# Rotation tables, five weight pieces and one bias row: three edits in a two-layer attention and expert kernel

## The chip, the cores and the metric

The kernel runs on one core of a Trainium2 chip. The time is device microseconds of one execution, from several runs: 1812.05 us in the median of 3 runs (1810.89 to 1814.98). One further execution was profiled; its rows are what this document reads. Engines are named as in the profile: PE is TensorE (PEld its weight loads), DVE is VectorE, ACT is ScalarE, POOL is GpSimd, SP is the engine that issues most DMAs.

## The reference

Two layers work on x, 64 sequences of 64 tokens of width 256, so 4096 tokens, which the kernel cuts into NT = 32 tiles of 128. Each layer is a gated cross attention followed by a gated mixture of experts.

```python
x = x + tanh(g_xattn[0]) * L0_xattn(layernorm(x), ctx, ...)   # 16 heads of 128, 4 key/value heads
x = x + tanh(g_ffn[0])   * L0_ffn(layernorm(x), ...)          # 8 experts, top 2, silu(x w0) * (x w1), then wo
x = x + tanh(g_xattn[1]) * L1_xattn(layernorm(x), ctx, ...)   # 16 heads of 16
x = x + tanh(g_ffn[1])   * L1_ffn(layernorm(x), ...)          # 12 experts, top 2, with a capacity

# in L0_xattn: queries and keys are rotated by tables of cos and sin of position times frequency
freqs = pos[:, None, :, None] * inv_freq
emb = concatenate((freqs, freqs), axis=-1)
return x * cos(emb) + rotate_half(x) * sin(emb)

# in L1_xattn: the last projection has a bias
delta = nan_clean(ctx @ Wo.T + bo)
```

## The kernel before

The kernel is five programs, one behind the other, with all engines meeting between them: `attention0`, `route0`, `experts0`, `attention1`, `experts1`. Each engine has its own stream of instructions, written out by hand; within a stream the order is fixed, and engines wait for each other on semaphores. Most products of f32 data are made as three f16 products: a number is split into a high f16 part (scaled by 64 for weights) and a low f16 part, the rest; the sum is hi*hi + hi*lo + lo*hi.

**attention0.** First a start: weights of layer 0 are loaded in pieces of 128 x 1024 through six staging slots, ACT makes the high part (`high_only`, L163), DVE the low part (`low_scaled`, L169), and tile 0 is projected. Then `iteration(t, p, c)` runs for each step, with three tiles in flight: tile t is normalized, projected (L540), rotated (L803, L804) and turned (L597); tile p = t-1 goes through the softmax (`maximum`, `exponentials` L1014, `normalize`, `turn_P` L630, `weigh_v` L645, `low_out` L843); tile c = t-2 goes through the output projection (L655). `iteration(1, 0, None)` is written out; 30 more run in a loop (on PE as 15 turns of two), and the last ones are written out again. PE's order inside an iteration is fixed: output projection of c, `x_turn`, `turn_P(p, 0)`, k0, k1, q2, ..., `move_rq` (L607). PSUM banks are shared by turns: the product v1 goes into the bank of q0 and so waits until DVE has rotated q0 and ACT has squared it (L985); q3 follows q2 in the same way.

**The rotation tables** (`RopeTables`). cos and sin of position times frequency for all 32 tiles are made in five parts: part 0 for tiles 0 and 1, part 1 for tiles 2 to 9, part 2 for 10 to 17, part 3 for 18 to 25, part 4 for 26 to 31. For each, DVE reduces the angles in seven steps (`reduce`, L96 to L102, 128 x 1024 elements for parts 1 to 3, 768 for part 4), ACT takes two sines (`sines`, L112 to L115: Abs, Sin, Sin), and SP stores the part in DRAM (`store`, L120), from where each tile's rows are loaded again (`raw`, L356 to L359). All parts share one set of buffers. Parts 2 to 4 are made behind one another between the start and `iteration(1, 0, None)`, on DVE, ACT and SP alike; then ACT takes tanh of a gate (L1114), for which DVE waits (`ac_const`), and the iterations begin.

**route0** finds each token's experts (DVE, one-hot matrices; PE counts and builds an index, `pick` L1310) and at the same time splits the 24 weight pieces of layer 0's experts. ACT makes the high part (L163). The low part is made on PE: `remainder` multiplies the f32 piece by 64 times the identity (L1300) and subtracts the high part (L1303) in PSUM, and ACT copies it out (`low`, L1272). SP loads piece n into its slot once the low part of piece n-6 is made (L150). PE's order: remainder 0, the counts, remainders 1 to 6, then 16 picks with a remainder behind every second, then the other remainders. DVE ends with the expert numbers, `dest` (L1250) and three small operations for the weights (L1253 to L1255). Then all engines meet, and `experts0` begins with a turn of rows (L1416).

**attention1** runs `iteration(g, odd)` with up to eleven tiles in flight, one per turn. On PE: `turn_y`, `turn_context`, `query_key`, `route`, `result`, `weigh`, `turn_x`, `weigh`, `value`, `scores`. `result(t)` (L1836, L1838) first multiplies a row of ones (`row1`, 1 x 128, f32) by the bias `bo` (1 x 256, f32), so that every row of the PSUM tile holds the bias, and then adds the two f32 products of the output projection:

```python
pe.matmul(fin[:, D:2 * D], row1[:, :], k1.bo[:, :], start=True, stop=False)
for h in range(DC):
    i = pe.matmul(fin[:, D:2 * D], cxT[:, h, :], k1.wo[:, h, :], start=False, stop=(h == DC - 1))
```

Before its loop, POOL sets constants (L1675 to L1681) and fetches the rows of tile 0 (L1703), and DVE prepares constants one by one (L2032 to L2041, each waiting for the one before).

Of the kernel before, what the change touches and what calls it, by code (L numbers as in the profile page):

```python
# [13 lines left out]
P = 128  # L14
D = 256
# [32 lines left out]
class RopeTables:  # L48
# [33 lines left out]
    def reduce(self, dve, k):  # L82

        def chain(instruction):
            self.steps += 1
            instruction.then_inc(self.step, 1)
            dve.wait_ge(self.step, self.steps)
# [5 lines left out]
        if k:  # L93

            dve.wait_ge(self.made, 3 * k)
        chain(dve.tensor_tensor(y, self.pos_f[:, part, :].broadcast_to(shape), self.freq[:, :, :].broadcast_to(shape),  # L96
                                ALU.mult))
        chain(dve.tensor_scalar(r, y, 1.0 / TWO_PI, ROUND, ALU.mult, ALU.add))
        chain(dve.tensor_scalar(r, r, -ROUND, None, ALU.add))
        for pi in (PI_A, PI_B, PI_C):  # L100
            chain(dve.scalar_tensor_tensor(out=y, in0=r, scalar=-pi, in1=y, op0=ALU.mult, op1=ALU.add))
        dve.tensor_scalar(y, y, -3.1415925, 3.1415925, ALU.max, ALU.min).then_inc(self.reduced, 1)  # L102
# [75 lines left out]
def attention0(nc, NT, a, rope_dram, context_dram, wq, wk, wv, wo, weights, later, constants, const_done, ident, X, y1, logits):  # L178
# [21 lines left out]
    with ExitStack() as ctx:  # L200
# [105 lines left out]
        K, QK, QKV, ALL = 1, 5, 6, 10  # L306
        kv_out = sem("kv_out")
# [3 lines left out]
        def _(sp):  # L311
# [65 lines left out]
            for k in range(2, len(rope.parts)):  # L377
                rope.store(sp, k)
            load(2)
            sp.wait_ge(rope.stored, 16 * len(rope.parts))  # L380
            with sp.Fori(0, NT - 3) as c:
                store(c)
                load_res(c + 1)
                load(c + 3)
# [377 lines left out]
        def _(dve):  # L762
# [109 lines left out]
            def iteration(t, p, c):  # L872
# [77 lines left out]
        def _(act):  # L950
# [86 lines left out]
            def iteration(t, p, c):  # L1037
# [73 lines left out]
            for k in range(2, len(rope.parts)):  # L1111
                rope.sines(act, k)
# [6 lines left out]
            with act.Fori(0, NT - 2) as c:  # L1119
                iteration(c + 2, c + 1, c)  # L1120
# [17 lines left out]
def top2(dve, chain, values, order, hot, best, t, m):  # L1138
# [4 lines left out]
    for slot in range(2):  # L1143
# [5 lines left out]
        if slot == 0:  # L1149
            chain(dve.scalar_tensor_tensor(out=values, in0=hot[:, 0, :, :], scalar=-1e30, in1=values, op0=ALU.mult,  # L1150
                                           op1=ALU.add))


def route0(nc, NT, J, logits, consts, dest, weight, expert, index, weights, ident, y1, rows, rows_in):
# [3 lines left out]
    with ExitStack() as ctx:  # L1158
# [28 lines left out]
        dv_step, dv_hot, pe_count, dv_pick, pe_pick, ac_const, pe_rest = map(  # L1187
            sem, ("dv_step", "dv_hot", "pe_count", "dv_pick", "pe_pick", "ac_const", "pe_rest"))
        HOT, DIFF, INDEX = 1, 2, 3
        CONST, EXP = 2, 3  # L1190
        split = WeightSplit(nc, ctx, "split_b", weights, 6)
        N, R = len(split.pieces), B // 4
        block = ctx.enter_context(nc.Block())
# [3 lines left out]
        def _(dve):  # L1197
# [51 lines left out]
            chain(dve.tensor_copy(expert[:, :], expf[:, :]))  # L1249
            chain(dve.tensor_copy(dest[:, :, :].rearrange("p k t -> p (k t)"), rowf[:, :]))  # L1250
# [14 lines left out]
        def _(act):  # L1265
# [3 lines left out]
            def low(n):  # L1269

                act.wait_ge(pe_rest, n + 1)
                act.activation(split.pieces[n][2], rest[n % 2][:, :], ACT.Copy).then_inc(split.low_made, 1)  # L1272

            for n in range(N):
                split.high_only(act, n, n + 1)
                if n >= 1:
# [4 lines left out]
            low(N - 1)  # L1281

        @block.sync
        def _(sp):
            split.load(sp)

        @block.tensor
        def _(pe):
            pe.wait_ge(ac_const, CONST)

            def remainder(i):
                n = i
# [21 lines left out]
            M = N  # L1314
# [229 lines left out]

class Constants1:


    def __init__(self, nc, stack, NT, a):
# [5 lines left out]
        self.bo = sb("bo", [1, D])  # L1554
# [8 lines left out]
                      (self.bk[:, :], a["a1_bk"]), (self.bv[:, :], a["a1_bv"]), (self.bo[:, :], a["a1_bo"]),  # L1563
# [13 lines left out]
def attention1(nc, NT, k1, consts, X, sorted0, context_dram, dest, weight, wq, wk, wv, router, ident, tgates, logits,  # L1577
# [5 lines left out]
    with ExitStack() as ctx:  # L1583
# [11 lines left out]
        row1 = sb("row1", [1, P])  # L1595
# [78 lines left out]
        def _(pool):  # L1674
            pool.memset(half_neg[:, :], -0.5).then_inc(p_const, 1)  # L1675
            pool.memset(eps[:, :], EPS_LN).then_inc(p_const, 1)
            pool.memset(row1[:, :], 1.0).then_inc(p_const, 1)
            pool.memset(vz[:, :, :, :], 0.0).then_inc(p_const, 1)
            pool.wait_ge(p_const, 4)
            for j in range(2):  # L1680
# [66 lines left out]
            pool.wait_ge(p_const, 6)  # L1747
# [3 lines left out]
        def _(pe):  # L1751
            pe.wait_ge(k1.landed, k1.LOADED)
            pe.wait_ge(p_const, 6)
# [126 lines left out]
        def _(dve):  # L1880
# [159 lines left out]
            for h in range(DC):  # L2040
                chain(dve.tensor_scalar(key_bias[:, h, :], consts["pair"][:, :], k1.bk[:, h:h + 1], None, ALU.mult))  # L2041
            walk(dve, iteration)

        @block.scalar
        def _(act):
# [3 lines left out]
            act.wait_ge(p_const, 6)  # L2049
# [383 lines left out]
def layout(i, NT=32):  # L2433
# [29 lines left out]
        "a1_bv": columns(i["L1_xattn_bv"]), "a1_bo": np.asarray(i["L1_xattn_bo"]).reshape(1, D),  # L2463
# [22 lines left out]
```

## Time and profile before

| | us |
|---|---|
| median of 3 runs | 1812.05 |
| lowest and highest | 1810.89, 1814.98 |
| profiled execution, its own time | 1812.1 |
| its span, first to last instruction | 1810.3 |
| PE busy in the span | 1690.6 (93%) |
| DVE busy | 1245.4 (69%) |
| ACT busy | 1080.8 (60%) |
| POOL busy | 894.7 (49%) |
| TensorE clock granted, mean | 0.969 |

A timeline row gives start, duration, engine, line, operation, what it writes and reads, how many instructions of a kind are merged in it, and in brackets how long the engine was idle before it and what ended that. Lines are those of the kernel before. An engine that is not the bottleneck may be idle at no cost. Of the granted clock, 1.00 is 2.4 GHz and 0.50 is 1.2 GHz.

### The profile page before, as it was taken

The numbers are of one execution on the slowest core, as the hardware profiler recorded it, in microseconds if no ns is written. First come the engines' busy times: TensorE is split into PE (matmuls) and PEld (weight loads), VectorE is DVE, ScalarE is ACT, GpSimd is POOL, SyncE is SP. The second block draws the span as 40 slices with busy tenths as digits, with TensorE's granted clock in tenths as the row PEclk, the third lists the DMA queues.
The fourth block names the chain that finished last, engine by engine and source line by source line (L and its number), as shares of the span: only waits on it lengthen the run. The fifth ranks groups of instructions, "written<-read, shape, count | busy, mean of one in ns | idle before, by whom it ended". The sixth has DMA issues, their size and how long they took to land. (4 is left out here: it accounts for less than half of the span.)

```text
span 1810.3 us, 46671 instructions
## 1 busy us (share of the span) xinstructions
PE 1690.6 (93%) x13736; PEld 1249.0 (69%) x13736; DVE 1245.4 (69%) x2674; ACT 1080.8 (60%) x3186; POOL 894.7 (49%) x1270
## 2 busy tenths in 40 slices
PE   3199999999999999999997999999998799999799
PEld 1177777777777777777776546666665688888477
DVE  6577777877778777787775824444444577877666
ACT  4476777767777677776775553333332466667343
POOL 4166767767677676776762012222220566665100
PEclk8599999999999999999999999999999799999899
DMA  5110110101101011010120631111111211111011
GB/s 184 67 31 20 38 31 25 38 19 38 33 24 38 19 38 33 23 38 19 38 63 10 209 116 58 59 59 59 59 59 42 60 45 52 43 48 34 1 33 62
DMA packets 108570, 88.85 MB, mean 49 GB/s; under 512 B 48113, under 2 KB 98930, under 8 KB 108498
## 3 DMA queue, kind: packets, MB, share of 16 engines
q1 hardware_dynamic: 102018, 70.14, 13.1%
q0 software_dynamic: 6480, 17.70, 3.6%
q8 instruction: 51, 0.84, 0.2%
q14 instruction: 21, 0.17, 0.0%
HBM read 61.70 MB, written 26.08 MB: 48 GB/s over the span
## 5 line engine op out<-in xcount | busy, mean ns | idle before, releaser
L1014 ACT ACTIVATE score<-score,nb,rqT 128x128 f32<-128x128 f32 x512 | 224.0, 449 | 1.3 <-DVE nb L826 1.3
L1388 POOL DMA_INDIRECT e_rows<-y,index x67 | 63.3, 944 | 256.8 <-PE e_turn_x L1416 256.8
L439 POOL TENSOR_TENSOR q<-q 128x512 f32<-128x512 f32 x128 | 159.1, 1274 | 21.0 <-DVE q L804 20.9
L843 DVE TENSOR_TENSOR attnT_lo<-outp,attnT_hi 128x512 f16<-128x512 f32 x128 | 87.7, 685 | 105.3 <-ACT attnT_hi L1028 105.3
L1492 ACT ACTIVATE e_iThi<-e_turn_i 128x512 f16<-128x512 f32 x71 | 42.4, 597 | 170.0 <-PE e_turn_i L1424 170.0
L655 PE MATMUL outp<-wo_hi,attnT_hi 128*128 128x256 f16 x512 | 140.6, 275 | 1.4 <-DVE attnT_lo L843 1.4
L655 PE MATMUL outp<-wo_lo,attnT_hi 128*128 128x256 f16 x512 | 140.3, 274 | 0.0
L655 PE MATMUL outp<-wo_hi,attnT_lo 128*128 128x256 f16 x512 | 140.2, 274 | 0.0
L622 PE MATMUL score<-kT,qT 128*128 128x128 f32 x1024 | 135.8, 276 | 0.0
L645 PE MATMUL outp<-PT,v 128*128 128x256 f32 x512 | 131.9, 380 | 3.8 <-DVE attnT_lo L843 3.8
L622 PEld LDWEIGHTS score<-kT,qT 128*128 128x128 f32 x1024 | 127.6, 193 | 1.7
L1014 ACT ACTIVATION_READ_ACCUMULATOR score<-score,nb,rqT 128x1 f32 x512 | 115.0, 225 | 0.0
L979 ACT ACTIVATE proj<-proj 128x128 f32<-128x128 f32 x256 | 69.2, 271 | 76.4 <-DVE k L804 72.7
L1432 PE MATMUL e_up<-e_w_hi,e_xThi 128*128 x284 | 108.2, 381 | 1.1 <-DVE e_xTlo L1511 1.1
L1432 PE MATMUL e_up<-e_w_lo,e_xThi 128*128 x284 | 108.3, 381 | 0.0
L1432 PE MATMUL e_up<-e_w_hi,e_xTlo 128*128 x284 | 108.1, 381 | 0.0
L465 POOL TENSOR_TENSOR rq<-rq,half_neg 128x8 f32<-128x8 f32 x64 | 105.0, 1641 | 5.0
L540 PE MATMUL proj<-wq_hi,kv_hi 128*128 128x512 f16 x256 | 98.3, 384 | 9.4 <-DVE wq_lo L169 6.9
L439 POOL TENSOR_TENSOR k<-k 128x512 f32<-128x512 f32 x64 | 84.3, 1317 | 42.2 <-DVE k L804 42.2
L1703 POOL DMA_INDIRECT a_rows<-sorted,a_now x64 | 63.7, 995 | 79.4 <-DVE X L1897 68.8
L645 PEld LDWEIGHTS outp<-PT,v 128*128 128x128 f32 x512 | 89.8, 191 | 15.3 <-ACT PT L1022 2.9
L540 PE MATMUL proj<-wq_hi,kv_lo 128*128 128x512 f16 x256 | 98.2, 384 | 0.0
(328 smaller groups left out, 5396.3 us busy)
## 6 DMA issues: line engine op xcount, KB each, us to landing
sorted<-e_result SPq DMA_DIRECT2D x71, 128.0 KB, 1.7
split_b_stage<-in_e_w SPq DMA_DIRECT2D x16, 512.0 KB, 4.4
raw<-rope_tables SPq DMA_DIRECT2D x192, 32.0 KB, 2.0
xt<-in_x SPq DMA_DIRECT2D x32, 128.0 KB, 2.3
ctx<-in_ctxT SPq DMA_DIRECT2D x32, 128.0 KB, 2.2
xres<-in_x SPq DMA_DIRECT2D x32, 128.0 KB, 2.1
y<-yn SPq DMA_DIRECT2D x32, 128.0 KB, 1.7
split_b_stage<-in_e_wo SPq DMA_DIRECT2D x8, 512.0 KB, 3.8
```

The costliest lines, as they stand in the source:

```text
L439: pool.tensor_tensor(y, y, z, ALU.add).then_inc(po_add, 1)
L465: pool.tensor_tensor(rq[:, part], rq[:, part], half_neg[:, part], ALU.pow).then_inc(po_r, 1)
L540: i = pe.matmul(out, left(c, a), right(c, b), start=(n == 0), stop=(n == len(steps) - 1))
L622: i = pe.matmul(score[w % 2][:, m * P:(m + 1) * P], qT[:, b, h:h + 2, :], kT[:, b, h // GROUP, :], start=True, stop=True)
L645: i = pe.matmul(outp[:, k * 256:(k + 1) * 256], v[:, b, g * HD0:(g + 1) * HD0], PT[:, w % 2, 2 * k:2 * k + 2, :], start=True, stop=True)
L655: i = pe.matmul(outp[:, 0:D], attnT[a][:, h, :, :], wo[b][:, h * D:(h + 1) * D], start=(h == 0 and a == b), stop=(h == H0 - 1 and a == 1))
L843: dve.tensor_tensor(attnT[1][:, part, w // 2, :], outp[:, :].rearrange("p (h s) -> p h s", h=2 * GROUP), attnT[0][:, part, w // 2, :], ALU ...
L979: i = act.activation(y, y, ACT.Square, accum_out=ssk[:, n * KV0 + h:n * KV0 + h + 1])
L1014: i = act.activation(part, part, ACT.Exp, bias=nb[:, w % 2, m:m + 1], scale=rqT[:, w // 2, pair:pair + 1], accum_out=es[:, w % 2, m:m + 1])
L1388: pool.indirect_dma_start(rows[:, t % SLOTS, :], None, y1, bass.IndirectOffsetOnAxis(ap=index[:, t:t + 1], axis=0)).then_inc(rows_in[t % S ...
L1432: i = pe.matmul(bank[:, 0:width], left[a][:, k, c * P:(c + 1) * P], right[b][:, bass.ds(e * (chunks * width) + c * width, width)], start=( ...
L1703: pool.indirect_dma_start(rows[:, k, :], None, sorted0, bass.IndirectOffsetOnAxis(ap=now[:, k:k + 1], axis=0)).then_inc(rows_in[k], 16)
```

## The change

Three edits.

1. **Tables inside the iterations.** `reduce` is cut into seven steps (`reduce_step`). The first nine turns of attention 0's loop (c = 0 to 8, `TABLED` = 9) are written out on DVE, ACT and SP; the loop runs the other 21. Parts 2, 3 and 4 take three turns each: DVE makes steps 0 to 3 in the first and 4 to 6 in the second, at four places of the iteration (before `normalize(p, 0)`, before `low_out(p, 2)`, and two before `low_out(p, 3)`); ACT takes the sines in the third, behind `turned_P(p, 0)`; SP stores the part at the end of the turn after that. The three blocks between the start and `iteration(1, 0, None)` are gone. PE's and POOL's streams stay.
2. **Five low parts from DVE.** Pieces 15, 17, 19, 21 and 23 leave PE's remainders and ACT's copies; DVE makes them as scale-and-subtract, behind the expert numbers and ahead of `dest` and the weights. SP's load of pieces 21 and 23 waits for DVE's pieces 15 and 17.
3. **The bias in f16.** `bo` becomes a 64 x 256 f16 tile, its high part in rows 0 to 31 and 2048 times its low part in rows 32 to 63; `row1` becomes 64 x 128 f16, zero but for a one in row 0 and 1/2048 in row 32. One f16 product gives the bias. DVE makes the two parts in three more steps of its constants, POOL sets two more rows with a wait each, PE waits for DVE's constants too.

```diff
-    def reduce(self, dve, k):
+    STEPS = 7
+    def reduce_step(self, dve, k, step):
...
+        if step == 0:
+            if k:
+                dve.wait_ge(self.made, 3 * k)
+            i = dve.tensor_tensor(y, ...pos_f..., ...freq..., ALU.mult)
+        else:
+            dve.wait_ge(self.step, self.steps)
+        if step == 1:
+            i = dve.tensor_scalar(r, y, 1.0 / TWO_PI, ROUND, ALU.mult, ALU.add)
+        if step == 2:
+            i = dve.tensor_scalar(r, r, -ROUND, None, ALU.add)
+        if 3 <= step <= 5:
+            i = dve.scalar_tensor_tensor(out=y, in0=r, scalar=-pi, in1=y, op0=ALU.mult, op1=ALU.add)
+        if step == 6:
+            dve.tensor_scalar(y, y, -3.1415925, 3.1415925, ALU.max, ALU.min).then_inc(self.reduced, 1)
...
+        EVERY = 3
+        TABLED = EVERY * (len(rope.parts) - 2)
# SP of attention0
             load(1)
-            for k in range(2, len(rope.parts)):
-                rope.store(sp, k)
+            sp.wait_ge(rope.stored, 32)
             load(2)
+            for c in range(TABLED + 1):
+                store(c)
+                load_res(c + 1)
+                load(c + 3)
+                part = c // EVERY + 1
+                if c and c % EVERY == 0 and part < len(rope.parts):
+                    rope.store(sp, part)
...
# DVE's iteration
                 if p is not None:
                     maximum(p, 1)
+                    table(0)
                     normalize(p, 0)
...
+                    table(1)
                     low_out(p, 2)
...
+                    table(2)
+                    table(3)
                     low_out(p, 3)
# DVE's stream
-            for k in range(2, len(rope.parts)):
-                rope.reduce(dve, k)
             dve.wait_ge(ac_const, 2)
             iteration(1, 0, None)
-            with dve.Fori(0, NT - 2) as c:
+            for c in range(TABLED):
+                part = c // EVERY + 2
+                iteration(c + 2, c + 1, c, part if c % EVERY < 2 and part < len(rope.parts) else None, 4 * (c % EVERY))
+            with dve.Fori(TABLED, NT - 2) as c:
                 iteration(c + 2, c + 1, c)
# ACT's iteration
                     turned_P(p, 0)
+                if part is not None:
+                    rope.sines(act, part)
# route0
+class TurnedSplit(WeightSplit):
+    FROM = 14
+    def by_dve(self, n):
+        return n > self.FROM and n % 2 == 1
+    def low_dve(self, dve, dv_low):
+        for n, (_, high, low) in enumerate(self.pieces):
+            if self.by_dve(n):
+                dve.wait_ge(self.high_made, n + 1)
+                dve.scalar_tensor_tensor(out=low, in0=self.slot(n), scalar=WSCALE, in1=high, op0=ALU.mult,
+                                         op1=ALU.subtract).then_inc(dv_low, 1)
...
             chain(dve.tensor_copy(expert[:, :], expf[:, :]))
+            split.low_dve(dve, dv_low)
             chain(dve.tensor_copy(dest[:, :, :].rearrange("p k t -> p (k t)"), rowf[:, :]))
...
# attention1
-        row1 = sb("row1", [1, P])
+        row1 = sb("row1", [2 * LOW_AT, P], F16)
+        bo = sb("bo_parts", [2 * LOW_AT, D], F16)
...
-                pe.matmul(fin[:, D:2 * D], row1[:, :], k1.bo[:, :], start=True, stop=False)
+                pe.matmul(fin[:, D:2 * D], row1[:, :], bo[:, :], start=True, stop=False)
...
+            chain(dve.tensor_copy(bo[:, :], k1.bo[:, :]))
+            chain(dve.tensor_tensor(k1.bo[low, :], k1.bo[low, :], bo[low, :], ALU.subtract))
+            chain(dve.tensor_scalar(bo[low, :], k1.bo[low, :], LOW_SCALE, None, ALU.mult))
             walk(dve, iteration)
```

## Rows read from the trace of the kernel before

**Rows 1.** Timeline, PE, the first product of iteration 1.
```profile
88.19 0.66 PE L532 MATMUL turnA<-ident,xn 128*128 128x128 f32 x2 [36.86 <-DVE xn L778]
```
**Rows 2.** Timeline, DVE, table steps of part 2 and the begin of iteration 1.
```profile
55.37 1.22 DVE L96 TENSOR_TENSOR angle<-pos_f,freq 128x1024 f32<-128x1024 f32 x1
56.62 0.69 DVE L98 TENSOR_SCALAR turns<-angle 128x1024 f32<-128x1024 f32 x1
...
58.08 3.74 DVE L101 SCALAR_TENSOR_TENSOR angle<-turns,angle 128x1024 f32<-128x1024 f32 x3
...
85.98 0.43 DVE L770 BATCH_NORM_STATS2 stats<-xt 128x6 f32<-128x256 f32 x1 [4.32 <-ACT tgate L1117]
```
**Rows 3.** Timeline, ACT, from the start's end to the gate.
```profile
53.90 0.18 ACT L1006 ACTIVATE rqT<-turnA 128x16 f32<-128x16 f32 x1
62.58 1.06 ACT L112 ACTIVATE turns<-angle 128x1024 f32<-128x1024 f32 x1 [8.50 <-DVE angle L102]
...
84.12 1.28 ACT L1114 ACT_TABLE_LOAD   x1
```
**Rows 4.** Windows: length, then busy PE, PEld, DVE, ACT, POOL; clock, DMA share, GB/s.
```profile
371.00:933.00 562.00, 562.00 (x3976) 427.96 (x3975) 437.13 (x855) 416.46 (x1437) 403.77 (x537) 1.00 0.13 33
1072.00:1075.80 3.80, 3.80 (x12) 1.67 (x11) 0.42 (x1) 1.26 (x3) 0.76 (x1) 0.56 0.47 121
```
**Rows 5.** Timeline, ACT, route0: low part 14, high part 16, low part 23.
```profile
1048.69 1.02 ACT L1272 ACTIVATE e_w_lo<-r_rest 128x1024 f16<-128x1024 f32 x1 [1.97 <-PE r_rest L1303]
1049.61 1.05 ACT L163 ACTIVATE e_wo_hi<-split_b_stage 128x1024 f16<-128x1024 f32 x1
...
1068.02 1.02 ACT L1272 ACTIVATE e_wo_lo<-r_rest 128x1024 f16<-128x1024 f32 x1 [1.12 <-PE r_rest L1303]
```
**Rows 6.** Timeline, PE, the first product of experts0.
```profile
1070.26 0.41 PE L1416 MATMUL e_turn_x<-ident,e_rows 128*128 128x128 f32 x2 [2.27 <-DVEq L1507]
```
**Rows 7.** Timeline, PE, attention1: the bias and the projection behind it.
```profile
1547.68 0.69 PE L1836 MATMUL a_fin<-a_bo,a_row 1*128 1x256 f32 x2
1548.30 1.13 PE L1838 MATMUL a_fin<-a_wo,a_cxT 128*128 128x256 f32 x4
```
**Rows 8.** Timeline, DVE, one iteration: the idle times at the four places.
```profile
401.11 0.18 DVE L832 RECIPROCAL er<-es 128x4 f32<-128x4 f32 x1 [0.83 <-ACT score L1014]
...
421.02 0.69 DVE L843 TENSOR_TENSOR attnT_lo<-outp,attnT_hi 128x512 f16<-128x512 f32 x1 [1.52 <-ACT attnT_hi L1028]
...
424.58 0.69 DVE L843 TENSOR_TENSOR attnT_lo<-outp,attnT_hi 128x512 f16<-128x512 f32 x1 [1.74 <-ACT attnT_hi L1028]
```
**Rows 9.** Timeline, POOL, in the start, beside DVE's low parts.
```profile
45.48 1.18 POOL L463 TENSOR_TENSOR rq<-ssq,eps_q 128x8 f32<-128x8 f32 x1
```
**Rows 10.** Timeline, POOL, the end of one iteration.
```profile
394.67 0.20 POOL L463 TENSOR_TENSOR rq<-ssq,eps_q 128x8 f32<-128x8 f32 x1 [1.30 <-DVE ssq L812]
394.95 1.64 POOL L465 TENSOR_TENSOR rq<-rq,half_neg 128x8 f32<-128x8 f32 x1
```
**Rows 11.** Timeline, PE, the same iteration: v1 and the move of rq.
```profile
388.04 0.38 PE L540 MATMUL proj<-wv_hi,kv_hi 128*128 128x512 f16 x1
388.25 0.38 PE L540 MATMUL proj<-wv_lo,kv_hi 128*128 128x512 f16 x1
...
397.30 0.41 PE L607 MATMUL turnA<-rq,ident 128*64 128x8 f32 x8
```
**Rows 12.** Timeline, ACT, the same iteration: squares of k0; squares of q0.
```profile
378.70 0.26 ACT L979 ACTIVATE proj<-proj 128x128 f32<-128x128 f32 x1 [2.31 <-DVE k L804]
...
386.22 1.13 ACT L985 ACTIVATE sq<-proj 128x512 f32<-128x512 f32 x2
```
**Rows 13.** Timeline, DVE, route0, the first operation behind the expert numbers.
```profile
1047.95 0.35 DVE L1250 CAST dest<-r_rowf 128x64 int32<-128x64 f32 x1
```
**Rows 14.** Timeline, DVE, attention1: its first row, and a wait in a later tile.
```profile
1406.99 0.48 DVE L1897 SCALAR_TENSOR_TENSOR X<-a_rows,a_share,X 128x256 f32<-128x256 f32 x1 [1.36 <-DMA a_rows<-sorted,a_now]
...
1551.93 0.26 DVE L1935 RECIPROCAL a_total<-a_outp 128x16 f32<-128x16 f32 x1 [0.69 <-PE a_outp L1822]
```

More of the change, by code:

```diff
@@ L92, in reduce @@
         y, r = self.angle[:, 0:n, :], self.turns[:, 0:n, :]
[L93 to L102, printed above, removed]
+        if step == 0:
+            if k:
+                dve.wait_ge(self.made, 3 * k)
+            i = dve.tensor_tensor(y, self.pos_f[:, part, :].broadcast_to(shape), self.freq[:, :, :].broadcast_to(shape),
+                                  ALU.mult)
+        else:
[5 more added lines that the diff above has]
+        if 3 <= step <= 5:
+            pi = (PI_A, PI_B, PI_C)[step - 3]
+            i = dve.scalar_tensor_tensor(out=y, in0=r, scalar=-pi, in1=y, op0=ALU.mult, op1=ALU.add)
+        if step == 6:
+            dve.tensor_scalar(y, y, -3.1415925, 3.1415925, ALU.max, ALU.min).then_inc(self.reduced, 1)
+        else:
+            i.then_inc(self.step, 1)
+            self.steps += 1
+    def reduce(self, dve, k):
+        for step in range(self.STEPS):
+            self.reduce_step(dve, k, step)
     def sines(self, act, k):
@@ L376, in _ @@
             load(1)
-            for k in range(2, len(rope.parts)):
-                rope.store(sp, k)
+            sp.wait_ge(rope.stored, 32)
             load(2)
+            for c in range(TABLED + 1):
[5 more added lines that the diff above has]
+                    rope.store(sp, part)
+                if c % 8 == 6 and c // 8 + 3 <= len(rope.parts):
+                    sp.wait_ge(rope.stored, 16 * (c // 8 + 3))
             sp.wait_ge(rope.stored, 16 * len(rope.parts))
-            with sp.Fori(0, NT - 3) as c:
+            with sp.Fori(TABLED + 1, NT - 3) as c:
                 store(c)
@@ L870, in keep_logits, with iteration, table @@
                                   ALU.mult).then_inc(dv_gate, 1)
-            def iteration(t, p, c):
+            def iteration(t, p, c, part=None, first=0):
+                def table(k):
+                    if part is not None and first + k < rope.STEPS:
+                        rope.reduce_step(dve, part, first + k)
                 if t is not None:
@@ L1035, in turned_y, with iteration @@
                 act.activation(ynT[:, :], turnA[:, 0:D], ACT.Copy).then_inc(ac_yT, 1)
-            def iteration(t, p, c):
+            def iteration(t, p, c, part=None):
                 if t is not None:
@@ L1110, in _ @@
             moved_rq(0)
-            for k in range(2, len(rope.parts)):
-                rope.sines(act, k)
             act.wait_ge(const_in, 16 * 9)
@@ L1118, in _ @@
             iteration(1, 0, None)
-            with act.Fori(0, NT - 2) as c:
+            for c in range(TABLED):
+                part = c // EVERY + 2
+                iteration(c + 2, c + 1, c, part if c % EVERY == 2 and part < len(rope.parts) else None)
+            with act.Fori(TABLED, NT - 2) as c:
                 iteration(c + 2, c + 1, c)
@@ L1151, in top2, with turn, load_both @@
                                            op1=ALU.add))
+class TurnedSplit(WeightSplit):
+    FROM = 14
+    def by_dve(self, n):
+        return n > self.FROM and n % 2 == 1
+    def turn(self, n):
+        return sum(self.by_dve(k) == self.by_dve(n) for k in range(n))
+    def load_both(self, sp, dv_low):
+        for n, (src, _, _) in enumerate(self.pieces):
+            m = n - self.SLOTS
+            if m >= 0:
+                sp.wait_ge(dv_low if self.by_dve(m) else self.low_made, self.turn(m) + 1)
+            sp.dma_start(self.slot(n), src).then_inc(self.loaded[n % self.SLOTS], 16)
+    def low_dve(self, dve, dv_low):
[4 more added lines that the diff above has]
+                                         op1=ALU.subtract).then_inc(dv_low, 1)
 def route0(nc, NT, J, logits, consts, dest, weight, expert, index, weights, ident, y1, rows, rows_in):
@@ L1186, in route0 @@
         minus = sb("r0_minus", [P, P], F16)
-        dv_step, dv_hot, pe_count, dv_pick, pe_pick, ac_const, pe_rest = map(
-            sem, ("dv_step", "dv_hot", "pe_count", "dv_pick", "pe_pick", "ac_const", "pe_rest"))
+        dv_step, dv_hot, pe_count, dv_pick, pe_pick, ac_const, pe_rest, dv_low = map(
+            sem, ("dv_step", "dv_hot", "pe_count", "dv_pick", "pe_pick", "ac_const", "pe_rest", "dv_low"))
         HOT, DIFF, INDEX = 1, 2, 3
         CONST, EXP = 2, 3
-        split = WeightSplit(nc, ctx, "split_b", weights, 6)
+        split = TurnedSplit(nc, ctx, "split_b", weights, 6)
         N, R = len(split.pieces), B // 4
+        turned = [n for n in range(N) if not split.by_dve(n)]
         block = ctx.enter_context(nc.Block())
@@ L1269, in low @@
             def low(n):
-                act.wait_ge(pe_rest, n + 1)
-                act.activation(split.pieces[n][2], rest[n % 2][:, :], ACT.Copy).then_inc(split.low_made, 1)
+                i = split.turn(n)
+                act.wait_ge(pe_rest, i + 1)
+                act.activation(split.pieces[n][2], rest[i % 2][:, :], ACT.Copy).then_inc(split.low_made, 1)
             for n in range(N):
                 split.high_only(act, n, n + 1)
-                if n >= 1:
+                if n >= 1 and not split.by_dve(n - 1):
                     low(n - 1)
@@ L1280, in _ @@
                     act.activation(diff[:, :], diff[:, :], ACT.Exp).then_inc(ac_const, 1)
-            low(N - 1)
+            if not split.by_dve(N - 1):
+                low(N - 1)
         @block.sync
         def _(sp):
-            split.load(sp)
+            split.load_both(sp, dv_low)
         @block.tensor
@@ L1312, in pick @@
                 i.then_inc(pe_pick, 1)
-            M = N
+            M = len(turned)
             FIRST = 7
@@ L1542 @@
 SCALE1 = HD1**-0.5
+LOW_AT = 32
+LOW_SCALE = 2048.0
 class Constants1:
```

26 lines of the change are left out of this document (14 added, 12 removed).

## The prediction, made before the change was run

> **What bounds the kernel now.** The profiled execution took 1812.1 us (span 1810.3), the median of the three timed runs is 1812.05, so the sum below is made against 1812.1 and needs no correction. About 0.2% (3.6 us) is what a measurement of this kernel can tell from no change.
>
> I read the busy shares first: PE 93%, far above the others, so most stages should be a chain of PE work, and an edit pays where it takes PE's work or PE's idle time away. Then the timeline of PE for its idle times, then the other engines at those places. The first thing to see is a hole: PE stands idle for 36.86 us before the first product of iteration 1 at 88.19 [rows 1]. From 55.37 on DVE makes table steps, and then waits for ACT's gate until 85.98 [rows 2]; ACT does sines and loads the gate's function table only at 84.12 [rows 3]. Behind the hole the windows show some twenty iterations of attention 0 with PE busy for 562.00 of 562 us at clock 1.00, so 28 us each [rows 4]; DVE, ACT and POOL have about a quarter of their time free, in known places. In route0 low part 14 begins at 1048.69 and low part 23 at 1068.02: nine remainders in 19.33 us, 2.15 each, and ACT waits for PE before each [rows 5]. In attention1 PE is likewise nearly always busy, some 8.3 us for each tile, of which the bias takes 0.62 [rows 7].
>
> **Tables: what is gained.** DVE is free at 55.37, ACT at 54.08 (53.90 + 0.18). Without the three blocks the table load begins at 54.08 instead of 84.12, Tanh and its scaling follow as before, and DVE begins iteration 1 at 85.98 - 30.04 = 55.94. The tile's loads have landed by then. **-30.0.** PE's idle time shrinks from 36.86 to 6.8 us; what it waits for next is still tile 1's normalization, only earlier. It has been idle long enough to restart at the lower clock as now, so I book no difference for that.
>
> **Tables: what they cost inside, ACT.** In three iterations (c = 2, 5, 8) ACT takes the sines behind `turned_P(p, 0)`. Three operations of 1.06, each begun 0.10 before the one before ends [rows 3, 5], are 2.98; with one table load of 1.28 [rows 3] that is 4.26, into an idle time of 2.31 [rows 12]. The squares of k0 come 1.95 late; the return to the exponentials' table is another load of 1.28, so ACT is 3.2 late at the squares of q0. Now these end at about 386.8 (the first of a pair that begins at 386.22) [rows 12], then at 390.0; PE wants the bank for v1 at 388.04 [rows 11]. PE stands for 2.0 us, three times: **+6.0.** The ends: ACT takes back idle time elsewhere and PE stands 1.0 each time, or the delay comes again at q3 and the whole lag less the slack at the next wait is paid, 4.4. I take 2.0, as v1's slack is the row nearest to the place.
>
> The trace shows a table load at 84.12 that takes 1.28 [rows 3]. The Trainium skill (ScalarE: Activation LUTs, What ACT_TABLE_LOAD costs) puts a switch of sets at some 2.7 us, since a drain of the engine goes with the load. By that rule the two switches would make ACT 2.8 later still, each of the three iterations would pay 4.8 instead of 2.0, and the sum would be 8.4 higher; the trace has no such drain at the gate, so I keep 1.28.
>
> **Tables: DVE and POOL.** The steps go to four places. Step 0 or 4 (1.22, 1.25) goes in front of `normalize`, into an idle time of 0.83 [rows 2, 8]: DVE is 0.4 late, and PE needs the result about 1 us after it is made, so nothing. Steps 1 and 5 (0.69, 1.25) fit into 1.52 [rows 8]. Steps 2 and 3 together (1.94) meet 1.74 [rows 8]; the low part behind them is 0.2 late and has slack. Their true cost is on POOL: there the root of the sums is taken while DVE runs these steps. Beside DVE's two-input steps a 128x8 POOL operation took 1.18 [rows 9], in the iterations it takes 0.20 [rows 10]. If POOL only runs when DVE's steps are done, its power (1.64 from 394.95, so ended at 396.59) ends 1.8 later, at 398.4, and PE's move of rq is due at 397.30 [rows 10, 11]: 1.15 in each of c = 0, 3, 6. In c = 1, 4, 7 only step 6 (0.69) stands there, against 0.7 of slack: 0.1. Sum **+3.75**; the ends are 0 (POOL isn't held) and 5.8 (the whole 1.94, three times). SP's three stores of a part stand at the end of turns 3, 6 and 9, and part 2 is first read by the load of tile 10 in turn 7, some 110 us later (parts 3 and 4 later still), so neither the stores nor SP's waits for them cost anything.
>
> Tables in all: -30.0 + 6.0 + 3.75 = **-20.25**, from -30 + 3 = -27 to -30 + 13.2 + 5.8 = -11.
>
> **Low parts from DVE.** PE loses five remainders (5 x 2.15 = 10.7), but then ACT sets the end. From 1049.61 it has eight high parts at 0.95 (1.05 less the overlap of 0.10) and the low parts 16, 18, 20, 22 at 0.92 [rows 5]: the last ends at 1061.1 instead of 1069.04. DVE ends later: high part 23 has seven high and three low parts before it, so ends at 1049.61 + 6.65 + 2.76 + 1.05 = 1060.1; DVE's scale-and-subtract is one of the size of L101, 3.74 / 3 = 1.25 [rows 2], to 1061.3; then come `dest` and the three small operations, which now take 1.18 from 1047.95 [rows 13], and did lie beside other work. End at 1062.6 with a semaphore's delay: **-6.4.** Ends: -8.0 if ACT decides; -2.3 if PE's gaps of 0.7 there bring the clock down, as four of its remainders would take twice as long. Pieces 21 and 23 are freed by DVE at 1049.2 and 1052.9 and wanted at 1056.2 and 1059.0; a load takes 4.4 or less, so they come in time. If they didn't, each us late counts in full.
>
> **The bias.** One f16 product of 256 columns instead of f32 in two passes. Products of 512 columns follow each other every 0.21 us (388.04, 388.25) [rows 11]; half of that is 0.11, the ends are 0.11 and 0.22. The pair takes 0.62 (1547.68 to 1548.30) [rows 7]. I take 0.15, so 0.47 each. About 30 of the 32 tiles run with PE as the bound: -14.1. POOL's two more constants, each with a wait, are two 128-element operations ahead of the first fetch of rows, +0.4; DVE's three more steps (some 1.1 in all) end before the first rows, for which it waits 1.36 [rows 14]. **-13.7**, from -16 to -8, as DVE, too, has only 0.69 to spare at its reciprocal [rows 14].
>
> **Sum.** -20.25 - 6.4 - 13.7 = -40.35; 1812.1 - 40.35 = **1771.7 us**. The ends of the unknown costs about it: 1766 to 1777 if they don't all go one way.
>
> **The rivals.** *Attention1 is held by DVE or POOL (0.12).* DVE waits only 0.69 for PE in a tile; if the chain through DVE, not PE, sets the turn, the bias gives 0 to 3 and the time is 1783. Against it: PE's nearly full row. *Table work costs double (0.12).* The squares' lag comes again at q3 and POOL's hold at a second place: 20 instead of 9.75, 1782. *Table work costs little (0.13).* POOL isn't held and ACT takes its lag back: 2 to 3 instead of 9.75, 1764. *The tail of route0 runs at the lower clock or waits for its loads (0.05):* 1776. *A table switch is dearer in the middle of work (0.02):* ACT stops for as long again as the load, so twice 1.28 more in each of three iterations, 7.7 in all: 1779. The page named above has this as its rule. *The blocks leave, but the start isn't earlier (0.02)*, since something else is late, a load or the gate's constants: then the two other edits and the 9.75 inside the iterations are left, 1802. *Slower (0.02):* behind PE's idle 2.27 at the start of experts0 the clock fell to 0.56 for 3.8 us [rows 4, 6]; a stall of 2.0 inside the iterations could do so, too. As it fell, it cost 1.7, which three times is 5 and belongs to the double cost. But stalls that recur in each of the nine iterations could keep it at 1.2 GHz: a stretch of L us costs L / 2, and from 88 us on (9.8 in each) the whole gain of 40.35 is gone; at 10.5 in each it would be 1819. Against it stands the 3.8.
>
> **How the numbers follow.** The forecast as worked out has 0.52, the rivals 0.12, 0.12, 0.13, 0.05, 0.02, 0.02 and 0.02. The range from 1763 to 1784 takes in the forecast with its bounds and the first five rivals but for their outer parts. Faster 0.96, within 0.2% 0.02, slower 0.02.
>
> **What would show it.** Right: DVE's first statistics of tile 1 near 56 and PE's first product of iteration 1 near 58; the first nine turns of the loop 28 as now, with +1.15 (c = 0, 3, 6, PE waiting for POOL before the move of rq), +0.1, and +2.0 (c = 2, 5, 8, PE waiting for ACT before v1, two table loads in each); DVE's last weight operation the last work of route0, 6.4 nearer to the last pick; one short bias record per tile, tiles 0.47 shorter. Wrong: PE's waits at other places, a granted clock under 1.00 inside the nine turns, ACT or SP last in route0, tiles of attention1 as long as now with a wait for DVE in place of the bias.

## The result beside the prediction

The changed kernel takes 1767.39 us in the median (1764.53 to 1767.90), the kernel before beside it 1811.47: a ratio of 0.975, 95% interval 0.9733 to 0.9767, or 44 us less. Forecast were 1771.7, so 40.35 less, with 1763 to 1784 as the range. The profiled execution of the changed kernel has a span of 1765.1 us, against 1810.3 before: 45.2 less, which can be laid out by stage, by the start of products on PE. Between experts0 and attention1 the table is cut at the last group of products of experts0 (1398.10 before, 1367.44 after).

| stage, us | before | changed | difference | forecast |
|---|---|---|---|---|
| to the first product of iteration 1 | 88.19 | 58.10 | -30.09 | -30.0 |
| iteration 1 | 30.96 | 30.52 | -0.44 | 0 |
| the turns c = 0 to 8 | 254.16 | 262.21 | +8.05 | +9.75 |
| the other turns, to the first remainder of route0 | 625.97 | 624.49 | -1.48 | 0 |
| route0, to the first product of experts0 | 70.98 | 64.43 | -6.55 | -6.4 |
| experts0, to its last group of products | 327.84 | 327.69 | -0.15 | 0 |
| from there to the first bias of attention1 | 34.90 | 35.40 | +0.50 | +0.4 |
| attention1, first to last bias | 250.37 | 235.75 | -14.62 | -14.1 |
| the rest | 126.93 | 126.50 | -0.43 | 0 |

### The profile page after: what moved, and what is told of

Its sections match the earlier page's. It is cut to its first block and busy times, and to the rows that moved or that the text cites. A ratio compares the mean times of both kernels' runs of the same rounds, so it can differ in the third digit from the quotient of the medians.

```text
span 1765.1 us, 45643 instructions
## 1 busy us (share of the span) xinstructions
PE 1664.3 (94%) x13674; PEld 1235.4 (70%) x13674; DVE 1253.3 (71%) x2682; ACT 1082.6 (61%) x3187; POOL 911.7 (52%) x1272
## 5 line engine op out<-in xcount | busy, mean ns | idle before, releaser
L564 PE MATMUL proj<-wq_lo,kv_hi 128*128 128x512 f16 x256 | 98.2, 384 | 0.0
```

Source lines behind the costliest of these rows:

```text
L564: i = pe.matmul(out, left(c, a), right(c, b), start=(n == 0), stop=(n == len(steps) - 1))
```

## The profile after

**The start** (timeline of PE: start, duration, line, and in brackets the idle time and what ended it).

```profile
58.10 0.66 PE L556 MATMUL turnA<-ident,xn 128*128 128x128 f32 x2 [6.84 <-DVE xn L802]
```

This is the answer to [rows 1]: the idle 36.86 is 6.84, and it still ends with the normalized tile. Forecast were 58.15 and 6.8.

**The turns.** Each turn begins on PE with the two products `turnA<-ident,xn`, so the distance of two such rows is the length of a turn. From c = 0 on:

```profile
88.62 0.38 PE L556 MATMUL turnA<-ident,xn 128*128 128x128 f32 x2
...
117.57 0.38 PE L556 MATMUL turnA<-ident,xn 128*128 128x128 f32 x2
...
145.82 0.38 PE L556 MATMUL turnA<-ident,xn 128*128 128x128 f32 x2
...
176.31 0.38 PE L556 MATMUL turnA<-ident,xn 128*128 128x128 f32 x2
```

28.95, 28.25 and 30.49: the first turn of a part loses 0.71 against 28.24, the second nothing, the third 2.25. All nine are 28.95, 28.24, 30.50, 29.12, 28.24, 30.50, 28.56, 28.24, 29.86, and every turn behind them 28.24. The last part has 768 instead of 1024 elements a step, hence 0.32 and 1.62.

**Where the third turn loses it** (timelines of ACT and PE, c = 2).

```profile
148.74 1.08 ACT L125 ACTIVATE turns<-angle 128x1024 f32<-128x1024 f32 x1
149.83 1.28 ACT L126 ACT_TABLE_LOAD   x1
151.13 1.06 ACT L126 ACTIVATE table<-angle 128x1024 f32<-128x1024 f32 x1
152.09 1.13 ACT L128 ACTIVATE table<-turns,half_pi 128x1024 f32<-128x1024 f32 x1
153.13 0.26 ACT L1014 ACTIVATE proj<-proj 128x128 f32<-128x128 f32 x1
...
157.21 1.28 ACT L1049 ACT_TABLE_LOAD   x1
158.51 0.43 ACT L1049 ACTIVATE score<-score,nb,rqT 128x128 f32<-128x128 f32 x1
```
```profile
156.86 0.38 PE L564 MATMUL proj<-wq_hi,kv_hi 128*128 128x512 f16 x1 [0.43 <-ACT sq L1020]
...
162.77 0.38 PE L564 MATMUL proj<-wv_hi,kv_hi 128*128 128x512 f16 x1 [1.50 <-ACT sq L1020]
```

The idle 2.31 of [rows 12] is filled, a second load stands before the exponentials, and v1 waits 1.50 for the squares of q0, as foreseen. A wait of 0.43 at a product of q, for the squares made before, comes first; it was not foreseen.

**Where the first turn loses it** (timelines of DVE, POOL and PE, c = 0).

```profile
109.79 0.68 DVE L103 TENSOR_SCALAR turns<-turns 128x1024 f32<-128x1024 f32 x1
110.51 1.22 DVE L106 SCALAR_TENSOR_TENSOR angle<-turns,angle 128x1024 f32<-128x1024 f32 x1
```
```profile
109.95 0.58 POOL L487 TENSOR_TENSOR rq<-ssq,eps_q 128x8 f32<-128x8 f32 x1 [0.92 <-DVE ssq L836]
110.61 2.62 POOL L489 TENSOR_TENSOR rq<-rq,half_neg 128x8 f32<-128x8 f32 x1
```
```profile
113.29 0.41 PE L631 MATMUL turnA<-rq,ident 128*64 128x8 f32 x8 [0.64 <-POOL rq L489]
```

Against [rows 10] the sum takes 0.58 instead of 0.20 and the power 2.62 instead of 1.64, and PE waits 0.64 for POOL before the move of rq. The first row of DVE is step 2, the second step 3. Step 2 ends at 110.47 and so lies over the sum for 0.52; step 3 ends at 111.73 and lies over the power for 1.12.

**The tail of route0** (DVE, ACT, then PE).

```profile
1035.99 1.22 DVE L1215 SCALAR_TENSOR_TENSOR e_wo_lo<-split_b_stage,e_wo_hi 128x1024 f16<-128x1024 f32 x1 [1.58 <-ACT e_wo_hi L176]
...
1037.95 0.19 DVE L1322 TENSOR_TENSOR weight<-weight,r_diff 128x32 f32<-128x32 f32 x1
```
```profile
1035.84 1.03 ACT L1341 ACTIVATE e_wo_lo<-r_rest 128x1024 f16<-128x1024 f32 x1
```
```profile
1039.75 0.41 PE L1486 MATMUL e_turn_x<-ident,e_rows 128*128 128x128 f32 x2 [4.08 <-issue]
```

ACT ends at 1036.87, DVE at 1038.14 with the last small operation: DVE is last, by 1.3.

**The bias** (PE), and the start of attention1 (POOL).

```profile
1510.76 0.28 PE L1916 MATMUL a_fin<-a_bo_parts,a_row 64*128 64x256 f16 x1
1510.97 1.13 PE L1918 MATMUL a_fin<-a_wo,a_cxT 128*128 128x256 f32 x4
```
```profile
1371.64 0.10 POOL L1750 MEMSET a_half_neg<- 128x1 f32 x1 [30.13 <-POOLq L1405]
...
1374.27 0.95 POOL L1782 DMA_INDIRECT a_rows<-sorted,a_now  x1 [0.84 <-POOL a_vz L1760]
```

From the bias to the product behind it are 0.21 us, where [rows 7] had 0.62. From POOL's first constant to the first fetch are 2.63 (1.99 before).

## The experiments

The medians, each beside the kernel before in the same runs:

| kernel | us | before | ratio, 95% interval |
|---|---|---|---|
| tables_only | 1787.41 | 1815.05 | 0.9848 (0.9833 to 0.9863) |
| low_only | 1804.80 | 1815.05 | 0.9946 (0.9932 to 0.9959) |
| bias_only | 1801.08 | 1815.05 | 0.9922 (0.9908 to 0.9936) |
| spread | 1769.04 | 1815.05 | 0.9746 (0.9731 to 0.9761) |
| no_sine | 1761.03 | 1812.64 | 0.9708 (0.9688 to 0.9727) |
| switch_each_turn | 1779.56 | 1812.64 | 0.9814 (0.9796 to 0.9832) |
| changed_again | 1767.42 | 1812.64 | 0.9750 (0.9735 to 0.9765) |
| relieved | 1762.80 | 1812.64 | 0.9722 (0.9707 to 0.9737) |
| without_bias | 1780.55 | 1814.00 | 0.9814 (0.9800 to 0.9828) |
| without_tables | 1792.32 | 1814.00 | 0.9872 (0.9854 to 0.9890) |
| without_low | 1773.98 | 1814.00 | 0.9777 (0.9764 to 0.9790) |

changed_again is the changed kernel once more, run beside no_sine, switch_each_turn and relieved. Expected were 1765 to 1769 and the same turns to 0.1; the median is 1767.42, and the nine turns differ from those of the first profile by at most 0.03.

**One edit alone.** Each kernel is the one before with the lines of one edit of the diff shown above.

> The kernel before with edit 1 alone (tables inside the iterations). Theory: the start gives 30.1 (PE's first product of iteration 1 at 58.1 instead of 88.2), the nine turns take back 8.05, as in the changed kernel's trace: -22 us, so 1790, and the same six waits on PE (three of 0.6, 0.6, 0.2 before the move of rq, three of 1.5 before v1). Rival: the three edits aren't independent, and part of what the changed kernel gains beyond 40 belongs here (the end of attention 0 was 1.5 shorter there): -24, 1788, with the clock at the end of attention 0 at its upper level in every profile.

Measured: 1787.41, which is 27.6 below the kernel before in those runs; by the two profiled spans it is 23.0 (1787.3 against 1810.3). The nine turns are those of the changed kernel to 0.03, and PE waits at the same places. The start gave 28.7 and not 30.1 (first product of iteration 1 at 59.45), so start and turns together are worth 20.7 in this trace. Another 1.3 comes from the end of attention 0, with the clock at its upper level there, as the rival had it; the rest of the 23.0 lies behind attention 0, where this edit changes nothing. The median is beyond the rival's 24.

> The kernel before with edit 2 alone (five low parts from DVE). Theory: route0 from its first remainder to the first product of the experts takes 64.4 instead of 71.0, everything else as before: -6.5, so 1805. Rival: PE's shorter busy time lets the clock fall, so that experts0 pays part of it back: -3 or less, 1808.5, to be seen in the granted clock of the first 10 us of experts0.

Measured: 1804.80, as the theory has it, though 10.2 below the kernel before in those runs. Route0 takes 64.50. The clock did fall for longer about the head of experts0 (6.8 us instead of 3.4, of which 2.1 lie ahead of its first product), but experts0 took 327.86 to its last group of products, as before, so the rival's payback isn't there.

> The kernel before with edit 3 alone (bias in f16). Theory: the bias takes 0.21 instead of 0.62 of each tile of attention1, 32 x 0.41 = 13.2, and the start loses 0.6 on POOL: -12.6 from these two, and -14.5 with the 0.07 per tile that the changed kernel's trace shows beside it: 1797.5 to 1799.5. Rival: the tile's period is set by DVE and the changed kernel owes its shorter tiles to something else: under -6, over 1806, and a period over 8.1.

Measured: 1801.08, 14.0 below the kernel before in those runs, but 1.6 above the theory's range. By the profiled spans it is 8.8 (1801.5 against 1810.3): first to last bias takes 11.2 less, as the granted clock fell to 0.50 already at 1667, in the last tile; before, it fell behind the last tile. The bias has the 0.21 of the changed kernel, and the period of the tiles in the steady middle is 7.87 (8.32 before), under the rival's 8.1. So PE sets the period, not DVE.

**Left out one at a time.** In those runs the single gains sum to 51.8, where all together give 44 to 45. So the same was asked from the other side.

> The changed kernel without edit 3 (edits 1 and 2). Theory, the edits are worth what their stages show in the changed kernel's trace and don't act on each other: the bias is worth 13 to 14.5, so 1780.5 to 1782. Rival, the sums of the single edits (27.6, 10.2 and 14.0, in all 51.8 where the change gives 44 to 45) overlap: what is left out costs less than it gave alone.

> The changed kernel without edit 1 (edits 2 and 3). Theory: the tables are worth 22 (30.1 less 8.05) to 24: 1789.5 to 1791.5. Rival: alone they gave 27.6, by the median, and if that is their true worth the kernel takes 1795 here.

> The changed kernel without edit 2 (edits 1 and 3). Theory: the five low parts are worth 6.5: 1774. Rival: alone they gave 10.2, by the median, and if that is their true worth the kernel takes 1777.6 here.

Measured: 1780.55, 1792.32 and 1773.98; the second is 0.8 above the theory's range and below the rival's 1795. Against the 1767.42 of changed_again, which was taken in other runs, that is 13.1 for the bias, 24.9 for the tables and 6.6 for the low parts, 44.6 in sum: the gain of the change. With each median set against the kernel before in its own runs, the three are 11.8, 23.5 and 5.2. Either way each costs less when left out than it gave alone, as the rival has it, but the median of the kernel before itself stood between 1811.47 and 1815.05 in the sets of runs, and a shift of up to 3.6 is of the size of these differences (0.9 to 5.0). So the medians don't settle whether the edits act on each other. The stages speak against it: in all traces with the edit concerned, whatever else is in the kernel, route0 takes 64.1 to 64.6 (relieved, which changes it further, apart), the nine turns (where their code is the same) agree to 0.03, and the steady tile takes 7.82 to 7.87. The tables left out cost 1.5 to 2.9 more than their turns and their start show (22.0); 1.5 of that is the clock at the end of attention 0 (below).

**POOL, held by DVE's steps.**

```diff
-        EVERY = 3
+        EVERY = 4
...
-                iteration(c + 2, c + 1, c, part if c % EVERY < 2 and part < len(rope.parts) else None, 4 * (c % EVERY))
+                iteration(c + 2, c + 1, c, part if c % EVERY < 3 and part < len(rope.parts) else None,
+                          ((0, 1, 2), (3, 4), (5, 6), ())[c % EVERY])
...
```

> The changed kernel with four turns instead of three for each part, so that no turn has more than one table step before the last low part, and that one with a single input (step 2): steps 0, 1, 2 in the first turn, 3 and 4 in the second, 5 and 6 in the third, the sines in the fourth. Theory: PE's waits of 0.64, 0.64 and 0.24 before the move of rq come from POOL, which is held while DVE runs steps 2 and 3; they go, the waits before v1 stay: the first turns sum to 1.9 less, -2 us, 1765. Rival: POOL is late for another reason, or the late low part 3 itself delays the turn: the waits stay, or come in other turns, 1767.

The turns of the first part are 28.24, 28.24, 28.24 and 30.48, those of the second alike, and of the third 28.24, 28.24, 28.24, 29.84: the waits for POOL are gone, those before v1 stay. DVE and POOL, first turn:

```profile
108.04 0.68 DVE L103 TENSOR_SCALAR turns<-turns 128x1024 f32<-128x1024 f32 x1
109.86 0.69 DVE L867 TENSOR_TENSOR attnT_lo<-outp,attnT_hi 128x512 f16<-128x512 f32 x1 [1.14 <-ACT attnT_hi L1064]
```
```profile
108.20 0.58 POOL L487 TENSOR_TENSOR rq<-ssq,eps_q 128x8 f32<-128x8 f32 x1 [0.92 <-DVE ssq L836]
108.86 1.64 POOL L489 TENSOR_TENSOR rq<-rq,half_neg 128x8 f32<-128x8 f32 x1
```

With step 3 gone the power is back at 1.64; beside step 2 alone the sum still takes 0.58. So in the changed kernel step 3 cost POOL 0.98 and step 2 cost it 0.38. One could think that a step with two inputs (step 3) holds POOL and one with a single input (step 2) only slows it. The changed kernel's second turn speaks against that: there the same sum lies beside step 5, which has two inputs (DVE, POOL, c = 1).

```profile
135.34 1.40 DVE L106 SCALAR_TENSOR_TENSOR angle<-turns,angle 128x1024 f32<-128x1024 f32 x1
```
```profile
135.61 1.20 POOL L487 TENSOR_TENSOR rq<-ssq,eps_q 128x8 f32<-128x8 f32 x1
```

Step 5 lies over it for 1.13, and the sum takes 1.20, 1.00 longer. Beside either kind of step the operation takes longer by the time that the step lies over it, less 0.13 to 0.15; the two-input steps cost more because they last longer. The low part behind them, which also lies over the power (109.86 above), costs nothing.

The whole time doesn't show the 2 us: 1769.04 against 1767.39 and 1767.42, so the forecast of 1765 for it failed. In its profiled execution the clock takes them back at two places, the end of attention 0 (1.6) and the start of attention1 (4.5), where it was higher in the first profile of the changed kernel (below). The other executions have no trace, but the mean granted clock of each is on record: 0.975 or 0.976 in all four of spread, 0.977 to 0.981 in the four of the changed kernel beside the kernel before, 0.975 to 0.978 in the five of changed_again.

**The table loads, by taking them away.**

```diff
-        act.activation(self.table[:, 0:n, 1, :], y, ACT.Sin).then_inc(self.made, 1)
+        sine = ACT.Sin if k < 2 else ACT.Abs
+        act.activation(self.table[:, 0:n, 1, :], y, sine).then_inc(self.made, 1)
...
-        act.activation(self.table[:, 0:n, 0, :], r, ACT.Sin, bias=self.half_pi[:, :], scale=-1.0).then_inc(self.made, 1)
+        act.activation(self.table[:, 0:n, 0, :], r, sine, bias=self.half_pi[:, :], scale=-1.0).then_inc(self.made, 1)
```

> The changed kernel with Abs in place of both Sin operations of parts 2 to 4, so that ACT has the same element work in these turns but no table load (left out: the tables of tiles 10 to 31 are not sines). Theory: of the 3.3 that ACT is late at the squares of q0 in c = 2, 5, 8, two loads are 2.6; the rest, 0.7, lies under v1's slack of 1.06, so the three turns (30.50, 30.50, 29.86) take 28.24: -6.1. Rival: the three operations of 1.06 in a row are what hurts, whatever their table: the turns keep more than half of their excess, -3 or less.

Measured: 1761.03, 6.4 below changed_again. The third turn:

```profile
146.81 0.38 PE L557 MATMUL turnA<-ident,xn 128*128 128x128 f32 x2
...
175.05 0.38 PE L557 MATMUL turnA<-ident,xn 128*128 128x128 f32 x2
```

28.24, and so are c = 5 and c = 8. The same 3 us of work on ACT cost nothing without the two loads.

**The table loads, by adding some.**

```diff
+                if part == "switch":
+                    act.activation(rope.turns[:, 0, 0:1], rope.angle[:, 0, 0:1], ACT.Sin)
...
             with act.Fori(TABLED, NT - 2) as c:
-                iteration(c + 2, c + 1, c)
+                iteration(c + 2, c + 1, c, "switch")
```

> The changed kernel with one Sin of 128 x 1 behind turned_P(p, 0) in each of the 21 looped turns, so that ACT changes its table twice in each of these. Theory, from the load's 1.28 and the 0.02 and 0.10 around it in the changed kernel: the first change falls into the idle 2.31, the second makes ACT 1.30 late at the squares of q0, of which v1's slack takes 1.06: 0.24 a turn, +5, 1772. Rival, a change that costs ACT some 2.7 in all (the Trainium skill, ScalarE: Activation LUTs, What ACT_TABLE_LOAD costs, has such a figure): ACT is 0.6 late at the squares of k0 and 3.3 at those of q0, 2.2 a turn, +46, 1813.

```profile
410.12 0.61 ACT L1057 ACTIVATE PT<-turnB 128x512 f32<-128x512 f32 x1
410.74 1.28 ACT L1083 ACT_TABLE_LOAD   x1
412.04 0.20 ACT L1083 ACTIVATE turns<-angle 128x1 f32<-128x1 f32 x1
413.17 0.26 ACT L1014 ACTIVATE proj<-proj 128x128 f32<-128x128 f32 x1 [0.92 <-DVE k L828]
```
```profile
422.80 0.38 PE L564 MATMUL proj<-wv_hi,kv_hi 128*128 128x512 f16 x1 [0.26 <-ACT sq L1020]
```

v1 waits 0.26, where 0.24 was expected. A load stands 0.01 behind the end of the operation before it and 0.02 ahead of the next, so a change of tables costs ACT 1.30 to 1.4, and not twice that; ACT still has 0.92 idle behind it. The turn is 28.65, 0.41 longer, not 0.24: some 0.15 is lost in gaps too small to be named. Twenty-one turns at 0.41 are 8.6, where 5 were expected. The median is 12 us above changed_again, and the rest isn't in the turns. By the profiled spans it is 10.3 (1779.9 against 1769.6): both traces have the longer of the clock's two dips told of below, and only this one has the shorter, of 1.5, and the longer turns and this dip together are close to the 10.3.

**What the traces point to.**

```diff
-        EVERY = 3
+        EVERY = 5
...
+        if step == 7:
+            dve.scalar_tensor_tensor(out=r, in0=y, scalar=-1.0, in1=y, op0=ALU.mult, op1=ALU.max).then_inc(self.reduced, 1)
...
-        act.activation(r, y, ACT.Abs).then_inc(self.made, 1)
+        if k < 2:
+            act.activation(r, y, ACT.Abs).then_inc(self.made, 1)
...
+                          ((0, 1, 2), (3, 4), (5, 6), (7,), ())[c % EVERY])
...
-            split.low_dve(dve, dv_low)
+            split.low_dve(dve, dv_low, 0, 16)
...
+            split.low_dve(dve, dv_low, 16, N)
...
-            pool.memset(row1[0:1, :], 1.0).then_inc(p_const, 1)
+            chain(dve.memset(row1[0:1, :], 1.0))
...
```

> The changed kernel, with what the traces point to: five turns for each part (steps 0, 1, 2; 3, 4; 5, 6; a seventh step on DVE, the larger of the angle and its negative, in place of ACT's Abs; the sines), the small operations of route0 ahead of DVE's low parts 17 to 23, and the row of ones set by DVE instead of POOL. Theory: the waits for POOL go (-1.9); ACT is 2.4 late at the squares of q0 instead of 3.3, so the sines' turns lose 1.3, 1.3 and 0.9 instead of 2.26, 2.26 and 1.62 (-2.6); route0 ends when the last low part does (-0.9); the first gather of attention1 starts 0.6 earlier (-0.6): -6, 1761. Rival: each of these was covered by something else and the gain stays under 2 us.

Measured: 1762.80 (1759.83 to 1763.08) against 1767.42 (1766.75 to 1771.35) for the changed kernel in the same runs, 4.6 less; no execution of the one overlaps those of the other. The fifth turn of a part:

```profile
200.05 0.38 PE L563 MATMUL turnA<-ident,xn 128*128 128x128 f32 x2
...
216.05 0.38 PE L571 MATMUL proj<-wv_hi,kv_hi 128*128 128x512 f16 x1 [0.84 <-ACT sq L1028]
...
229.59 0.38 PE L563 MATMUL turnA<-ident,xn 128*128 128x128 f32 x2
```

The sines' turns are 29.54, 29.54 and 29.11: 1.30, 1.30 and 0.87 over, as worked out, and all others 28.24. Route0 takes 63.53 instead of 64.43, and attention1 comes to its first bias in 34.75 instead of 35.40. In all 6.1, as expected; of this 1.0 goes back in experts0, where the clock stays low for 6.8 us instead of 3.4. This is the fastest kernel of the study with the full computation.

## Why the prediction held, point by point

**The start** is right: what stood between the last work and the gate's table load was all there was. That it is right to 0.1 is partly luck, as the first product of iteration 1 stands between 56.75 and 59.45 in the nine traces with edit 1, and between 88.11 and 89.80 in the four without.

**ACT in the sines' turns** is right in place, mechanism and sum: 6.0 forecast, 2.26 + 2.26 + 1.62 = 6.14 measured. no_sine shows that it is the loads, spread that it isn't POOL. It was made of other pieces, though: 1.50 before v1, where 2.0 was forecast, as PE had already lost 0.43 at an earlier bank, and some 0.3 in gaps too small to be named. The third of these turns has shorter operations (768 elements), which the forecast's three equal terms left out. So the closeness of the sum is partly luck. The price of a load is the trace's 1.28, so the rival of the dearer switch is out.

**POOL** is right in place and mechanism, and the term was mis-sized: 3.75 forecast, 0.71 + 0.88 + 0.32 = 1.91 measured. The step that was mis-sized is the 1.8 by which the power was to end later "if POOL only runs when DVE's steps are done". Both steps hold POOL, but only while they lie over its operation: 0.52 of step 2's 0.68 and 1.12 of step 3's 1.22, each less some 0.14, which makes 0.38 + 0.98 = 1.36. Less the 0.7 of slack that the move of rq has, it leaves the 0.64 that PE waits. In c = 6 the steps have 768 elements, and PE waits 0.24; three equal terms were booked. The turns lose 0.4 more in all than these three waits, in small gaps. Step 6 alone cost nothing where 0.1 was booked: it makes the sum 0.38 longer, within the slack.

**Route0** is right: -6.55 against -6.4, with DVE last, as worked out, and ACT some 1.3 earlier. Of the bounds, neither the lower clock nor late loads came.

**The bias** is right in sum, by two errors that cancel, so by luck. The product takes 0.21, the upper end of 0.11 to 0.22, not the 0.15 taken, so a tile gains 0.41 and not 0.47. But PE was the bound in all tiles, and the period also fell by some 0.07 that isn't the bias: without_bias, low_only and tables_only, which have the old bias, run at about 8.25 where the kernel before ran at 8.32. As low_only and tables_only change nothing in attention1, this may be a difference between executions. without_bias gives the edit's worth, 11.8 to 13.1, for which 13.7 was forecast. The rival of a period held by DVE is out.

**What was not in the sum** is what was gained beyond 40.35: 3.7 us by the medians, 4.9 by the profiled spans. Of the 4.9, 1.84 is POOL, of which ACT takes 0.14 back. 1.48 is the clock at the end of attention 0. 0.44 is iteration 1, where the granted clock stood at 0.50 for 7.5 us behind the first product before, and for 6.7 in the changed kernel. The rest is small pieces and the 0.07 in each tile; the cause of the 0.07 stays open.

**The slower rival** had stalls of 2.0 that bring the clock down. A stall of 1.5 came in three turns (1.50, 1.50 and 1.46), and the granted clock stayed at its upper level through all of them, from 64.8 to 969 us.

## What to carry to other kernels

A hole in which the bounding engine waits for other engines' preparation can be filled by handing that work out in pieces to idle times of the steady loop; price each piece by the wait that its engine has there and by the slack of the one that comes next, since a delay is paid only beyond both. A piece is judged by what else shares its resource: here the idle time of DVE fitted, and POOL beside it paid. Two table loads in a turn cost more than the work that needed them, so work that can be done in another form on another engine should leave the run between the loads.

## What the runs showed of the hardware

**The clock differs between executions at places where the work is the same.** Windows of the kernel before, of the changed kernel and of changed_again (stretch, length, busy PE, PEld, DVE, ACT, POOL, then the granted clock, the DMA share and GB/s).

```profile
983.00:987.00 4.00, 3.53 (x19) 2.57 (x20) 4.00 (x7) 2.82 (x6) 0.00 (x0) 0.57 0.02 4
```
```profile
960.00:965.00 5.00, 4.03 (x37) 3.61 (x38) 4.33 (x7) 3.33 (x7) 0.00 (x0) 1.00 0.02 3
...
1396.00:1409.00 13.00, 12.74 (x229) 11.19 (x227) 7.94 (x23) 8.64 (x24) 7.08 (x12) 1.00 0.20 59
```
```profile
1395.00:1409.00 14.00, 14.00 (x133) 11.87 (x130) 5.19 (x15) 7.01 (x20) 4.97 (x7) 0.51 0.11 32
```

The first two rows are the same products at the end of attention 0, after the same idle times (1.42 and 1.41): at 0.57 before, at 1.00 in the changed kernel, a loss of 1.48. All four traces without edit 1 have this dip, of the nine with it only spread and switch_each_turn. The other two are the start of attention1 in two executions of the same kernel: one is back at 1.00 after 1396, the other stays at 0.51 until 1409, and its span is 4.5 longer (1769.6 against 1765.1). Of the thirteen traces spread, switch_each_turn and changed_again have this longer stretch. 4.5 is two thirds of the distance from the fastest to the slowest execution of the changed kernel (1764.53 to 1771.35), and 2 us of true gain don't stand out from it. What decides between the two isn't shown by these runs.

**POOL beside DVE** is held by DVE's table steps, f32 operations of 128 x 1024 between tiles, for the time that they lie over its own operation, less 0.13 to 0.15. With one input: 0.52 of overlap, and the sum takes 0.58 instead of 0.20. With two: 1.13, and the sum takes 1.20; 1.12, and the power takes 2.62 instead of 1.64. DVE's low part beside the power cost it nothing (1.64 in spread).

**A function table load** takes 1.28 us in the middle of work as at the start, with 0.01 to 0.02 on either side. The Trainium skill (ScalarE: Activation LUTs, What ACT_TABLE_LOAD costs) adds a drain of about the same length; in 21 turns with two loads each no such time appeared.
